# Expert tiles of 128 rows in pairs, with every expert's weights held in SBUF

## The edit

A tile now has 128 rows, and two tiles, which may belong to different experts, make a pair that takes the place of a tile: there are 20 pairs, 10 of them ahead of the last sequence's rows. The weights of all eight experts (4 MB) are loaded once, at the start of the last frame, into `w_all`, whose space earlier frames use for other tiles. VectorE reads each tile's expert into a register and copies its first-layer weights (128x512) to one of two buffers `w1_now`; TensorE reads the expert into a register as well and takes the second-layer weights from `w_all` in place. The two row loads of a pair are separate.

```diff
-TILE = 2 * P
-N_TILES = (NB * L + NE * (TILE - 1)) // TILE
+TILE = P
+PAIR = 2 * TILE
+N_TILES = 2 * -(-((NB * L + NE * (TILE - 1)) // TILE) // 2)
+N_PAIRS = N_TILES // 2
+W_COLS = 2 * HID
...
-N_FIRST = -(-((NB - 1) * L - NE * (TILE - 1)) // TILE)
+N_FIRST = -(-((NB - 1) * L - NE * (TILE - 1)) // TILE) // 2 * 2
+FIRST_PAIRS = N_FIRST // 2
...
+        w_all = sb("w_all", [P, NE * W_COLS])
...
-        wt = [carve([2 * HID]) for _ in range(BUFS)]
...
+        rt = [carve([2, ROW]) for _ in range(BUFS)]
+        w1_now = [carve([2, HID]) for _ in range(2)]
...
+                    if f == NB - 1:
+                        load_weights()
...
+                def load_weights():
+
+                    sp.wait_ge(S["e_done"], N_ST * (NB - 1))
...
+                    for e in range(NE):
+                        sp.dma_start(w_all[:, e * W_COLS:(e + 1) * W_COLS], w_exp[e]).then_inc(w_loaded, 16)
...
-                def load_tile(i):
...
+                def load_pair(i):
                     if i >= BUFS:
                         sp.wait_ge(S["oo_ready"], i - BUFS + 1)
...
+                    for h in range(2):
+                        row_at = sp.value_load(tile_row[0:1, 2 * i + h:2 * i + h + 1], min_val=0, max_val=NE * SEG)
+                        sp.dma_start(rt[i % BUFS][:, h, :], rows_dram[bass.ds(row_at, TILE), :])\
+                            .then_inc(rt_loaded[i % BUFS], 16)
...
                 def e_hidden(i):
-                    pe.wait_ge(wt_loaded[i % BUFS], loads_of(i))
+                    second_at(i)
+                    pe.wait_ge(S["w1_ready"], i + 1)
                     pe.wait_ge(S["x3s_ready"], i + 1)
                     for k in range(NHC):
                         if k % 2 == 0 and i > 0:
                             pe.wait_ge(S["hid_ready"], 2 * i + k // 2 - 1)
-                        last = mm(ps[:, 4 + k // 2, (k % 2) * TILE:(k % 2 + 1) * TILE],
-                                  wt[i % BUFS][:, k * P:(k + 1) * P], x3s[i % 2], start=True, stop=True,
-                                  skip_group_check=True)
+                        for h in range(2):
+                            at = (k % 2) * PAIR + h * P
+                            last = mm(ps[:, 4 + k // 2, at:at + P], w1_now[i % 2][:, h, k * P:(k + 1) * P],
+                                      x3s[i % 2][:, h * P:(h + 1) * P], start=True, stop=True, skip_group_check=True)
...
+                def second_at(i):
...
+                    w2_at.append([pe.value_load(tile_exp[0:1, 2 * i + h:2 * i + h + 1], min_val=0,
+                                                max_val=(NE - 1) * W_COLS) for h in range(2)])
...
                             last = mm(ps[:, 6 + i % 2, h * D:(h + 1) * D], hT[i % 2][:, k, h * P:(h + 1) * P],
-                                      wt[i % BUFS][:, HID + k * D:HID + (k + 1) * D], start=(k == 0),
+                                      w_all[:, bass.ds(w2_at[i][h] + (HID + k * D), D)], start=(k == 0),
                                       stop=(k == NHC - 1), skip_group_check=True)
...
+                def first_layer(i, ready, count):
...
+                    if i >= 2:
+                        dve.wait_ge(S["hid_done"], 2 * (i - 1))
+                    for h in range(2):
+                        w_at = dve.value_load(tile_exp[0:1, 2 * i + h:2 * i + h + 1], min_val=0,
+                                              max_val=(NE - 1) * W_COLS)
+                        ins = V.tensor_copy(w1_now[i % 2][:, h, :], w_all[:, bass.ds(w_at, HID)])
+                    ins.then_inc(S["w1_ready"], 1)
...
+                first_layer(0, "first_tiles", 2)
+                first_layer(1, None, 0)
                 y_norm(b, NG - 1)
                 f_stats(b)
                 activate_in(0)
                 f_xn2(b)
+                first_layer(2, None, 0)
                 combine(0)
                 activate_in(1)
+                first_layer(3, None, 0)
                 combine(1)
                 r_first(b)
                 r_place(b)
                 activate_in(2)
+                first_layer(4, None, 0)
                 combine(2)
                 next_tiles()
                 activate_in(3)
+                first_layer(5, None, 0)
                 combine(3)
                 next_places()
-                for i in range(4, N_FIRST):
+                for i in range(4, N_PAIRS):
                     activate_in(i)
-                    combine(i)
...
+                    if i + 2 < N_PAIRS:
+                        first_layer(i + 2, "tiles_ready" if i + 2 == FIRST_PAIRS else None, 3)
                     combine(i)
```

More of the change, by code:

```diff
@@ L62 @@
         "w_proj": D, "ln2_w": 1, "ln2_b": 1, "gate_w": NE, "gate_b": NE, "expert_rank": NE, "segment_start": NE,
-        "token_no": NT, "tile_pos": 2, "before": P, "tile_no": N_TILES, "tile_edges": N_EDGES}
+        "token_no": NT, "tile_pos": 1, "before": P, "tile_no": N_TILES, "tile_edges": N_EDGES}
 HL_PRODUCTS = ((0, 0), (1, 0), (0, 1))
@@ L134, in fused_block, with lent @@
         s_bias = sb("s_bias", [P, 1])
-        x_tok = sb("x_tok", [P, NT, D])
+        w_all = sb("w_all", [P, NE * W_COLS])
+        w_used = 0
+        def lent(*shape):
+            nonlocal w_used
+            size = int(np.prod(shape))
+            got = w_all[:, w_used:w_used + size]
+            w_used += size
+            return got.rearrange("p (a b) -> p a b", a=shape[0]) if len(shape) == 2 else got
+        x_tok = lent(NT, D)
         x_st = sb("x_st", [P, NT, 6])
@@ L142, in fused_block @@
         x_r1 = sb("x_r1", [P, NT])
-        xn = [sb(f"xn_{i}", [P, NT, D]) for i in range(3)]
-        xn1 = sb("xn1", [P, NT, D])
+        xn = [sb(f"xn_{i}", [P, NT, D]) for i in range(2)] + [lent(NT, D)]
+        xn1 = lent(NT, D)
         xnT_hl = sb("xnT_hl", [P, 2, PADL + L], FR)
-        xn1T = [sb(f"xn1T_{i}", [P, L]) for i in range(2)]
-        qk_hl = sb("qk_hl", [P, 4, L], FR)
+        xn1T = [lent(L), sb("xn1T_1", [P, L])]
+        qk_hl = lent(4, L).bitcast(FR)
         q_st = [sb(f"q_st{i}", [P, NG, L], FR) for i in range(2)]
@@ L150, in fused_block @@
         v_sb = sb("v_sb", [P, NT, H, 32])
-        th = sb("th", [P, NC, L])
-        u = sb("u", [P, NC, L])
-        hm = [sb(f"hm_{i}", [P, NC, L]) for i in range(2)]
+        th = lent(NC, L)
+        u = lent(NC, L)
+        hm = [lent(NC, L), sb("hm_1", [P, NC, L])]
         sq = th
-        srow = sb("srow", [64, L])
+        srow = lent(L)[0:64, :]
         h_mean = sb("h_mean", [P, NT])
@@ L161, in fused_block @@
         h_rs = sb("h_rs", [P, NT])
-        diag = sb("diag", [P, NT, P])
+        diag = lent(NT, P)
+        assert w_used == NE * W_COLS
         rbc = sb("rbc", [P, L])
@@ L211, in fused_block @@
         tile_exp = sb("tile_exp", [P, N_TILES], I32)
-        pad = room[:, 0:2 * ROW].rearrange("p (h r) -> p h r", h=2)
+        pad = room[:, 0:ROW]
         cap = sb("cap", [P, NE + 1])
@@ L233, in carve @@
             return got
-        wt = [carve([2 * HID]) for _ in range(BUFS)]
-        rt = [carve([2, ROW]) for _ in range(BUFS - 1)]
-        spare = qk_hl[:].rearrange("p q n -> p (q n)").bitcast(F32)
-        rt.append(spare[:, 0:2 * ROW].rearrange("p (h r) -> p h r", h=2))
+        rt = [carve([2, ROW]) for _ in range(BUFS)]
+        w1_now = [carve([2, HID]) for _ in range(2)]
         assert used <= HG * NT * L
         used = HG * NT * L
-        x3s = [carve([TILE]) for _ in range(2)]
-        hT = [carve([NHC, TILE]) for _ in range(2)]
+        x3s = [carve([PAIR]) for _ in range(2)]
+        hT = [carve([NHC, PAIR]) for _ in range(2)]
         fe = carve([2, D])
@@ L247, in fused_block @@
         assert used <= 2 * HG * NT * L
-        over = x_tok[:, 0, :].rearrange("p (e j) -> p e j", e=NE)
-        past = x_tok[:, 1, :].rearrange("p (i e) -> p i e", e=NE)
-        past_n = x_tok[:, 2, :].rearrange("p (i e) -> p i e", e=NE)
+        over = zr[:, 0:NE * N_EDGES].rearrange("p (e j) -> p e j", e=NE)
+        past = zb[:, 0:N_FIRST * NE].rearrange("p (i e) -> p i e", e=NE)
+        past_n = tz[:, 0:N_FIRST * NE].rearrange("p (i e) -> p i e", e=NE)
         out_no = [sb(f"out_no{r}", [P, 2], U32) for r in range(BUFS)]
@@ L265, in fused_block @@
             pad_set last_set again_ready tile_chain tiles_ready padded
-            first_chain first_tiles et_done x3s_ready hid_done hid_ready ye_done fe_ready te_ready ge_ready sg_ready
+            first_chain first_tiles et_done x3s_ready w1_ready hid_done hid_ready ye_done fe_ready te_ready ge_ready sg_ready
             oo_ready outno_ready""".split()
@@ L269, in fused_block @@
         rt_loaded = [sem(f"rt_loaded{r}") for r in range(BUFS)]
-        wt_loaded = [sem(f"wt_loaded{r}") for r in range(BUFS)]
+        w_loaded = sem("w_loaded")
         out_stored = [sem(f"out_stored{r}") for r in range(BUFS)]
@@ L280, in loads_of @@
         def loads_of(i):
-            return 16 * (i // BUFS) + 16
+            return 32 * (i // BUFS) + 32
         def m_head(i):
@@ L403, in frame @@
```

(100 more changed lines are left out.)

## What the kernel has to compute

```python
def _moe_mlp(x, gate_w, gate_b, w1, w2):
    b, n, d = x.shape                      # 8, 512, 128
    xf = x.reshape(b * n, d)
    logits = xf @ gate_w + gate_b
    one_hot = jax.nn.one_hot(jnp.argmax(logits, axis=-1), E, dtype=xf.dtype)   # E = 8
    h = jax.nn.gelu(jnp.einsum('td,edh->teh', xf, w1), approximate=True)       # hidden 512
    y = jnp.einsum('teh,ehd->ted', h, w2)
    out = jnp.einsum('te,ted->td', one_hot, y)
    return out.reshape(b, n, d)
...
x = x + _msa(_layernorm(x, ln1_w, ln1_b), w_qkv, w_proj)
x = x + _moe_mlp(_layernorm(x, ln2_w, ln2_b), gate_w, gate_b, w1, w2)
```

## The kernel as it stood

| | |
|---|---|
| median of three runs | 741.51 us |
| the profiled execution's own time | 736.66 us |
| its span in the profile | 734.9 us |
| TensorE matmul busy | 658.7 us (90%) |
| VectorE busy | 514.0 us (70%) |
| ScalarE busy | 430.1 us (59%) |
| mean granted TensorE clock | 0.952 |
| `prob<-w_exp_dram`, 512 KB each | 23 loads, 5.3 us to landing |
| `prob<-rows_dram`, 513 KB each | 18 loads, 4.4 us to landing |

### Profiler output for the unedited kernel

The page is one execution under the profiler, slowest core; times in us unless marked ns, Lnnn a source line. Parts: engine busy times, 40 slices in busy tenths (PEclk is TensorE's granted clock), DMA queues, the critical chain, the costliest instruction groups (busy, mean ns, idle before and its releaser), DMA issues.

```text
span 734.9 us, 11986 instructions
## 1 busy us (share of the span) xinstructions
PE 658.7 (90%) x3986; PEld 341.6 (46%) x3986; DVE 514.0 (70%) x1235; ACT 430.1 (59%) x831; POOL 171.9 (23%) x204
## 2 busy tenths in 40 slices
PE   3987999989998999999989999999999999788891
PEld 2443434543354345434433443344335447777771
DVE  5974877888788788879857898668768403634442
ACT  2343567666766676677657667666667674344540
POOL 7200301123013302131213124000400201534443
PEclk9885999999999999999989999799999999999996
DMA  7841100231142212122402241033100044778760
GB/s 208 182 101 29 31 17 2 87 75 46 36 94 60 73 59 68 38 73 74 78 9 74 80 67 60 16 90 56 59 17 2 27 159 148 230 261 261 257 226 2
DMA packets 33422, 64.86 MB, mean 88 GB/s; under 512 B 5693, under 2 KB 13886, under 8 KB 32464
## 3 DMA queue, kind: packets, MB, share of 16 engines
q1 hardware_dynamic: 28032, 48.85, 24.1%
q0 software_dynamic: 5328, 15.24, 6.5%
HBM read 40.97 MB, written 23.49 MB: 88 GB/s over the span
## 4 chain that ended last, share of the span: by engine, by line
PE 50%; DVE 15%; issue 10%; DMA 9%; SPq 7%; ACT 5%; POOL 3%; DVEq 0%; POOLq 0%; ACTq 0%
PE ps L685 13%; PE ps L659 11%; DVE mx L1509 7%; SPq L363 6%; PE ps L540 4%; DMA prob<-rows_dram 4%; ACT prob L1069 3%; PE ps L982 2%; PE ps L611 2%; PE ps L589 2%; PE ps L750 2%; DMA q_st<-crow 2%; PE ps L641 2%; PE ps L523 1%; PE ps L498 1%
## 5 line engine op out<-in xcount | busy, mean ns | idle before, releaser
L1509 DVE TENSOR_REDUCE mx<-ps 128x1 f32<-128x512 f32 x512 | 326.8, 683 | 100.7 <-PE ps L611 98.7
L1069 ACT ACTIVATE prob<-ps 128x512 f32<-128x512 f32 x512 | 277.8, 596 | 193.8 <-PE ps L659 193.5
L659 PE MATMUL ps<-q_st,k_st 26*128 26x512 f32 x512 | 150.6, 508 | 10.5 <-DMA q_st<-crow 7.9
L611 PE MATMUL ps<-k_st,q_st 24*128 24x512 f32 x512 | 141.1, 508 | 4.7 <-DVE mx L1509 3.2
L659 PEld LDWEIGHTS ps<-q_st,k_st 26*128 26x128 f32 x512 | 59.6, 186 | 156.3 <-ACT prob L1069 100.2
L685 PE MATMUL ps<-prob,v_sb 128*32 128x512 f32 x1024 | 129.7, 627 | 1.9 <-DVE zr L1600 1.8
L611 PEld LDWEIGHTS ps<-k_st,q_st 24*128 24x128 f32 x512 | 55.0, 189 | 14.9 <-DVE mx L1509 11.3
L1412 POOL DMA_INDIRECT out_dram<-prob,out_no x46 | 45.3, 985 | 53.8 <-DVE prob L1843 39.3
L540 PE MATMUL ps<-xnT_hl,wc_hl 128*128 128x512 f32 x192 | 55.3, 420 | 2.6 <-DVE u L1567 2.6
L685 PEld LDWEIGHTS ps<-prob,v_sb 128*32 128x32 f32 x1024 | 28.1, 112 | 60.2 <-issue 56.9
L1334 POOL DMA_INDIRECT rows_dram<-row,slot x32 | 32.1, 1005 | 67.2 <-DVE slot L1695 59.9
(11 more groups left out here) (215 smaller groups left out, 816.9 us busy)
## 6 DMA issues: line engine op xcount, KB each, us to landing
prob<-w_exp_dram SPq DMA_DIRECT2D x23, 512.0 KB, 5.3
prob<-rows_dram SPq DMA_DIRECT2D x18, 513.0 KB, 4.4
qk_dram<-qk_hl SPq DMA_DIRECT2D x7, 1024.0 KB, 3.9
q_st<-qk_dram SPq DMA_DIRECT2D x168, 32.0 KB
k_st<-qk_dram SPq DMA_DIRECT2D x168, 32.0 KB
rows_dram<-prob POOLq DMA_DIRECT2D x9, 513.0 KB, 14.3
qk_hl<-rows_dram SPq DMA_DIRECT2D x5, 513.0 KB, 3.9
x_tok<-x_dram SPq DMA_DIRECT2D x8, 256.0 KB, 3.2
```

Source lines behind the costliest of these rows:

```text
L611: mm(ps[:, at % 3, :], q_st[b % 2][rows, g, t * P:(t + 1) * P], k_st[b % 2][rows, g, :], start=True, stop=True).then_inc(S["m_done"], 1)
L659: mm(ps[:, e_bank(b, n), :], k_st[b % 2][rows, g, mt * P:(mt + 1) * P], q_st[b % 2][rows, g, :], start=True, stop=True).then_inc(S["e_done ...
L1069: A(prob[:, (g % 2) * HG + j, mt, :], ps[:, e_bank(b, n), :], ACT.Exp, scale=SCALE).then_inc(S["exp_done"], 1)
L1509: V.tensor_reduce(mx[:, g, t, j:j + 1], ps[:, at % 3, :], AX.X, ALU.max).then_inc(S["max_done"], 1)
```

## Expected

It took TensorE's serial wait for VectorE's weight copies to bound the expert stage: 646.6 + 10 + 83 + 15 for the tail, about 755 us of span, 761 us beside the median, range 741 to 785.

## Timing with the edit

Run time went up by 5.1%.

The changed kernel took 779.73 us (median of four, 773.8 to 787.18) against 742.13 us of the kernel before: 1.051 times as long, 95% interval 1.034 to 1.068. Measured again on another occasion it took 767.88 us against 739.95, by ratio 1.036 (1.027 to 1.046). The ratios leave out executions more than 1.5% above the fastest of the same kernel. The profiled execution took 773.8 us, with a span of 771.8 us.

A forecast was written before the change was run, and what follows sets the result against it.

The forecast's parts named there:

- The wait of 2.0 to 3.2 us: Expert stage, ahead of a pair's first layer: TensorE waits for three VectorE operations, two register reads and two copies.
- 6.4 us a pair: Expert stage: 3.8 us of TensorE work plus the wait of 2.0 to 3.2 us makes about 6.4 us.
- 83 us for the last 13 pairs: Rest of the expert stage: 13 pairs times 6.4 us is 83 us, where 16 tiles took 73.
- 0.76 us: TensorE's wait for three VectorE operations ahead of the copies, read from 679.11 to 679.87 us before the change.
- 1.31 us: Time SyncE needed between a weight load and the next row load, with two register reads in it.
- A copy of 0.3 to 0.7 us: VectorE's copy of 512 columns of weights, estimated from 0.42 us for 256 columns.
- The faster case: Register reads run ahead, copies take 0.3 us, early delay hidden: pair 5.2 us, span about 729, median 736 us.
- 10 us for the first seven pairs: Added because these pairs wait too and some copies stand behind the last sequence's closing work on VectorE.
- If a pair also took 4.6 us, that would give back about 14 us: Expert stage: gain if 20 pairs replaced 23 tiles at the same average time, with weight loads taken out.
- A lower clock in the longer gaps: A lower granted clock in TensorE's longer gaps could add to the forecast time; no size given.

## Review

### Why the prediction was right, and which steps missed

**The main cause is the place of VectorE's copy in its order.** TensorE's first layer of pair i+2 stands right behind the second layer of pair i, and VectorE copied its weights only after it had read that second layer. TensorE therefore stood still 2.6 to 2.8 us ahead of most first layers (2.1 to 3.6 us ahead of the others), 50.0 us in the run. With only the copy moved ahead of that step, the kernel took 742.6 us, 1.007 times the kernel before, where the changed kernel took 1.036 to 1.051 times as long. On the same chip, the changed kernel with a later weight load took 771.8 us, so the move is worth 29 us. With only the copies added to the kernel before, at the same place and without register reads, a tile rose from 4.58 to 5.62 us and the expert stage took 22.9 us more. (That kernel took 767.2 us against 737.0 us, but 7.4 us of it are a later start of the experts, which isn't the copies' doing.)

**The wait of 2.0 to 3.2 us: right; 6.4 us a pair: a little low, and 83 us for the last 13 pairs: right in part by luck.** The wait was 2.57 us in one plain pair: 0.8 us for the three VectorE operations that stand ahead of the copies, 0.56 us for the first register read, 1.17 us for two copies with the second read between them. The forecast's terms (0.76 us, twice 0.3 to 0.7 us, and 1.31 us if that is taken whole for two reads) add up to 2.7 to 3.5 us and not to 2.0 to 3.2; 1.31 us would have been too much for the reads, since one took 0.52 us and the second ran mostly under the first copy. From one first layer to the next a pair took 6.6 to 6.8 us (once 7.2), because the work between the waits was 4.06 us and not 3.8. The last 13 pairs took 83.1 us in all, where 13 times 6.4 was forecast as 83: the last two second layers run back to back with no wait between them, and that made up for the longer pair.

**A copy of 0.3 to 0.7 us: right.** It took 0.43 us for 512 columns, as long as an operation with two inputs took for 256. The Trainium skill, "VectorE: DVE Perf Modes", section "What auto-detection actually checks", says that an operation with a single source, from SBUF to SBUF, can run at twice the rate at any type, given matching or even outer dimensions, and one with two sources only where every tensor is of 16 bits; all tensors here are float32, and the two times agree with it.

**That register reads would not run ahead: right in the main.** The faster case that the prediction named needed VectorE's sequencer to read while the engine still worked, with a pair of 5.2 us. A read overlapped only the one operation then under way: the first started with the last, shortest of the three operations (722.5 beside 722.44 us), the second with the first copy (723.2 beside 723.16). With the reads left out the wait fell from 2.57 and 2.78 us to 1.52 us and the pair to 5.58 us.

**10 us for the first seven pairs: mis-sized.** They took 17.4 us more than the first seven tiles (65.2 against 47.8 us). TensorE waited for copies six times in this stretch, 3.36, 2.13, 3.61, 2.68, 2.75 and 2.66 us, 17.2 us together; 10 us is less than the forecast's own 2.6 us for each of them. Added to the kernel before, without register reads, the copies cost 6.2 us there. Moving the copy ahead of the second layer's intake gave back only 2.2 us of the 17.4: it took 7.1 us out of TensorE's idle time, but in that execution the granted clock of the stretch was 0.89 against 0.97, and the same matmuls took 4.9 us more. TensorE still waited 2.03, 2.91 and 2.31 us for three copies that also stand behind the last sequence's normalization and routing on VectorE. How much of the 17.4 us is due to that closing work isn't settled.

**The time ahead of the experts: not in the sum, and not the change's.** The sum had the experts start when they did before; in the profiled execution they started 10.0 us later. That the load of all weights holds back the last frame is ruled out: the same program started them at 598.24 us in another execution, against 598.81 us before, and with the load moved to the frame's end it took 1.033 times the kernel before, beside 1.036 unmoved. What goes with the start is TensorE's granted clock. Add up, in windows of 5 us to the first row load, the time times (1 - granted clock): 27.3 us in the kernel before (start 598.81 us), 37.6 us in the changed kernel (608.82), 27.3 us in its other execution (598.24), and 34.1 us in the kernel before with copies added (606.18). The differences in start, 10.0, -0.6 and 7.4 us, go with those in clock, 10.3, 0.0 and 6.8 us. Why the clock was lower in one execution of a program than in another isn't shown. These are two windows of the changed kernel, one ahead of the weight load (which was issued at 551.9 us) and the one in which it moved its data:

```profile
535.00:540.00 5.00, 5.00 (x19) 1.63 (x22) 3.00 (x7) 2.48 (x5) 2.08 (x2) 0.50 0.31 105
...
555.00:560.00 5.00, 5.00 (x45) 1.39 (x37) 2.56 (x4) 2.09 (x4) 0.00 (x0) 1.00 1.01 409
```

TensorE was busy throughout both, at 0.50 (the lower of its two levels, 1.2 GHz) in the first and at full clock during the load, when the DMA engines moved 409 GB/s at a busy share of 1.01.

**"If a pair also took 4.6 us, that would give back about 14 us": the loads went, and it was worth nothing.** The DMA share fell to about 0.35 and no pair waited for rows in the steady stretch, because TensorE was late anyway. The forecast put TensorE's waits down to row loads that share the DMA engines with the weights; with the copy moved ahead and no weight loads left, the transposes still waited 4.1 us for rows in five places from 680 to 732 us. So even then 13 pairs took 60.5 us and a pair 4.65 us, no less than the 4.58 us of a tile of the kernel before: the last 13 of 20 instead of 16 of 23 are 12.7 us less, and the first seven pairs, 15.2 us slower, use it up.

**In sum**, the forecast of 761 us lay under the median of 779.73 us. Of the profiled difference of 36.9 us it had 20: the missing 17 are the 10 us of the later start and 7.4 us in the first seven pairs. A lower clock in the longer gaps, which the forecast held possible, didn't come in the profiled execution: the clock was 1.00 from 660 to 760 us. When it was measured again, with the experts starting no later than before in the profiled execution, the changed kernel took 767.88 us against 739.95 us.

### What to carry to other kernels

Before work is handed to another engine, look for what stands ahead of it in that engine's own order. Here a copy could have been made from 712.97 us on, when the first layer that used its buffer was done, and was made at 723.16, because it was written behind an instruction that waits for the very engine the copy should feed; a producer with two buffers belongs ahead of that instruction. Removing loads pays only where a load is what TensorE waits for once the new waits are in.

### What the runs showed of the hardware

- A register read on VectorE from a tile in SBUF took 0.304 us, with 0.213 us of address arithmetic and a check of bounds behind it. It started no earlier than the operation just ahead of it (722.5 beside 722.44 us, 723.2 beside 723.16): leaving two out shortened the wait by 1.05 to 1.25 us.
- Two copies with register addresses ran 0.30 us apart, two with fixed addresses without a gap (0.75 us for both).
- TensorE's own register reads were nearly hidden: with them, 0.2 to 0.4 us were left ahead of most first layers once nothing else held it back; without them, in the kernel before, an unhindered first layer followed with no gap.
- VectorE didn't pass the ready copy ahead of the waiting step. The Trainium skill, "PSUM — Partial Sum Buffer", section "Engine vs sequencer instructions", states that VectorE's queue is strictly first in, first out; the trace agrees: the copy came at 723.16 us, behind the step that waited until 721.85, and moved only when its place in the program moved.
- TensorE, 60% busy with gaps of 2.6 us, had its full clock from 700 to 740 us, and 0.50 from 535 to 540 us, when it was busy throughout. Another execution of the same program had 0.67 from 675 to 685 us, where TensorE was busy 7.35 of 10 us. The two differed by 10.6 us in when the experts began.
